# Own tokens' gate projections as native fp32 products placed among the own projections, one silu over all gates, second state in freed memory

**Profiler page.** The page is one execution under the profiler, slowest core; times in us unless marked ns, Lnnn a source line. Parts: engine busy times, 40 slices in busy tenths (PEclk is TensorE's granted clock), DMA queues, the critical chain, the costliest instruction groups (busy, mean ns, idle before and its releaser), DMA issues. The chain is left out here.

```text
span 378.7 us, 6065 instructions; the slowest of 8 cores (369.8 to 378.7 us)
## 1 busy us (share of the span) xinstructions
PE 327.9 (87%) x2168; PEld 261.3 (69%) x2168; DVE 260.3 (69%) x465; ACT 194.3 (51%) x366; POOL 130.4 (34%) x179
## 2 busy tenths in 40 slices
PE   1558799999999999999967989876678799999994
PEld 1557577776777677777745865443553799999993
DVE  2559996899889956997997725977627456444424
ACT  2455555349544484339832636533536476655541
POOL 4357342213130223114733523311013166555530
PEclk9969999999999999999998996988899899999999
DMA  6992311040000091004300142000698446553201
GB/s 188 300 311 83 112 17 14 0 168 0 1 2 0 14 270 50 3 0 72 41 0 0 23 135 104 10 0 3 193 314 319 146 142 201 188 172 107 57 0 55
DMA packets 21157, 36.11 MB, mean 95 GB/s; under 512 B 4488, under 2 KB 6280, under 8 KB 20616
## 3 DMA queue, kind: packets, MB, share of 16 engines
q1 hardware_dynamic: 19016, 34.42, 29.0%
q0 software_dynamic: 2112, 1.31, 2.7%
HBM read 32.12 MB, written 4.92 MB: 98 GB/s over the span
## 5 line engine op out<-in xcount | busy, mean ns | idle before, releaser
L1032 PE MATMUL pj<-xt_hi,w_hi 128*128 128x256 f32 (+4 forms) x240 | 90.6, 378 | 11.4 <-ACT dt_heads L638 6.0
L1034 PE MATMUL pj<-xt_hi,w_lo 128*128 128x256 f32 (+4 forms) x240 | 82.2, 343 | 0.0
L1033 PE MATMUL pj<-xt_lo,w_hi 128*128 128x256 f32 (+4 forms) x240 | 82.0, 342 | 0.0
L1032 PEld LDWEIGHTS pj<-xt_hi,w_hi 128*128 128x128 f32 (+1 forms) x240 | 45.8, 191 | 22.1 <-issue 11.0
L600 ACT ACTIVATE raw<-pj 128x512 f32<-128x512 f32 (+1 forms) x46 | 23.4, 509 | 62.6 <-PE pj L1034 62.3
L1033 PEld LDWEIGHTS pj<-xt_lo,w_hi 128*128 128x128 f32 (+1 forms) x240 | 46.0, 192 | 8.2 <-issue 3.7
L1034 PEld LDWEIGHTS pj<-xt_hi,w_lo 128*128 128x128 f32 (+1 forms) x240 | 45.8, 191 | 5.8
L794 DVE SCALAR_TENSOR_TENSOR even_blocks<-raw,scan_vectors,even_blocks 128x256 f32<-128x256 f32 (+1 forms) x84 | 47.6, 629 | 0.1
L794 DVE SCALAR_TENSOR_TENSOR odd_blocks<-raw,scan_vectors,odd_blocks 128x512 f32<-128x512 f32 x54 | 38.3, 771 | 0.1
L1628 PE MATMUL gu_ps<-xt_hi,gu_w_hi 128*128 128x256 f32 x128 | 36.2, 283 | 0.9 <-DVE xt_lo L1545 0.9
L1630 PE MATMUL gu_ps<-xt_hi,gu_w_lo 128*128 128x256 f32 x128 | 36.2, 283 | 0.0
(11 more groups left out here) (224 smaller groups left out, 695.7 us busy)
## 6 DMA issues: line engine op xcount, KB each, us to landing
gu_w_raw<-in_w_gate SPq DMA_DIRECT2D x16, 256.0 KB, 3.9
gu_w_raw<-in_w_up SPq DMA_DIRECT2D x16, 256.0 KB, 4.2
dn_w_raw<-rotated_dram SPq DMA_DIRECT2D x16, 256.0 KB, 2.8
u_tiles<-in_u SPq DMA_DIRECT2D x3, 1024.0 KB, 9.5
odd_blocks<-in_w_in SPq DMA_DIRECT2D x10, 256.0 KB, 10.3
odd_blocks<-in_w_out SPq DMA_DIRECT2D x2, 1024.0 KB, 6.6
odd_blocks<-in_w_down SPq DMA_DIRECT2D x8, 256.0 KB, 7.2
rotated_dram<-odd_blocks SPq DMA_DIRECT2D x8, 256.0 KB, 2.9
```

Source lines behind the costliest of these rows:

```text
L1032: nc.tensor.matmul(dst, w_hi[:, n, k, 0:m], hi[:, k], start=(k == 0), stop=False)
L1033: nc.tensor.matmul(dst, w_hi[:, n, k, 0:m], lo[:, k], start=False, stop=False)
L1034: ins = nc.tensor.matmul(dst, w_lo[:, n, k, 0:m], hi[:, k], start=False, stop=(k == KD - 1))
```

**Timings so far.**

| | before |
|---|---|
| median of 3 runs | 382.64 us |
| profiled execution, its own time | 380.55 us |
| span of its slowest core (core 6) | 378.7 us |
| TensorE busy (matmul) | 327.9 us, 87% |
| VectorE busy | 260.3 us, 69% |
| ScalarE busy | 194.3 us, 51% |
| GpSimd busy | 130.4 us, 34% |
| products of all projections (L1032 to L1034), x240 each | 90.6, 82.0 and 82.2 us busy |

**Task.**

```python
zxbcdt = u @ in_proj_w.T                       # u: layer-normed, 2048 x 512
z, xBC, dt_raw = jnp.split(zxbcdt, [D_INNER, D_INNER + CONV_DIM], axis=-1)
xBC = silu(conv4(xBC) + conv_b)                # causal, per channel
x, B, C = jnp.split(xBC, [D_INNER, D_INNER + D_STATE], axis=-1)
dt = softplus(dt_raw + dt_bias)
y = chunked_scan(x, dt, -exp(A_log), B, C) + x * D
yg = y * silu(z)                               # the gate: z is 1024 channels
yn = yg * rsqrt(mean(yg * yg) + EPS) * norm_weight
x1 = residual + yn @ out_proj_w.T
...                                            # feed-forward with Hadamard transforms
```

**Patch.** The own tokens' normed x is copied once more, in plain fp32 (`own_x`), while block 3 runs. A gate tile is then four native fp32 products of the raw weights with `own_x`; the high and low parts of the gate weights, and the waits on them, are gone. Tiles 0 to 5 follow the own projections 5 to 10 one by one, tiles 6 and 7 come directly after the last of them, and the turn of the two PSUM banks is recounted. ScalarE copies each gate tile as it is and, after the convolution's silu, takes one silu over all 128x2048 gates. The second state lies behind the buffer of the first time-step rows, in memory that the first four gate weight tiles held, so GpSimd waits for four gate tiles before it writes there. The two buffers of decays stay as they were.

```diff
--- before.py
+++ after.py
@@ -36,6 +36,7 @@
 NI = INTER // P
 EPS = 1e-5
 KROWS = 102
+Z_AFTER = 5
 HCOLS = DI // 2
 SRC0, TGT0 = 64, 96
 
...
@@ -230,7 +231,8 @@
         assert 2 * (SM + HCOLS) <= 2 * DI and TB >= 2 * OWN and GRP * GP * Q <= NSL * (HALO + TB)
         scanmask = sb("scanmask", [P, OWN])
         csp = sb("cs_parts", [NH, 3, OWN], BF16)
-        states = [state, sb("state_next", [P, DI])]
+        states = [state[:], own_mem[:, 2048 + DI:2048 + 2 * DI]]
+        own_x = sb("own_tokens", [P, KD, OWN])
         dl = sb("decay_lhs", [P, 2, GRP, P], BF16)
         assert 2 * OWN == 512
 
...
@@ -301,7 +303,13 @@
 
         def turn(b, n):
 
-            return PI0[b] + 2 * b + n + ((n > AFTER_DT) + (n > AFTER_SUM) if b < NBK else 0)
+            return PI0[b] + 2 * b + n + ((n > AFTER_DT) + (n > AFTER_SUM) if b < NBK else max(0, n - Z_AFTER))
+
+        Z_AMONG = NR - Z_AFTER + 1
+
+        def z_turn(t):
+
+            return turn(NBK, Z_AFTER + t) + 1 if t < Z_AMONG else turn(NBK, NR) + 2 + t - Z_AMONG
 
         def bank(b, n):
             return pj[turn(b, n) % 2]
...
@@ -476,7 +484,6 @@
                 pool.wait_ge(tail_done, CI0[NBK])
                 pool.wait_ge(decayed, NBK)
                 pool.wait_ge(head_done, CI0[NBK + 1])
-                pool.wait_ge(z_lo, TI)
                 chain.wait(pool)
                 c4 = chunks(work[0][hi, :])
                 nc.gpsimd.tensor_tensor(chunks(work[1][hi, :]), c4[:, :, Q - 1:Q].broadcast_to([NH, NCH, Q]), c4,
...
@@ -528,16 +535,11 @@
                         src = a["c_dr"]
                         for k in range(2):
                             pool.dma_start(dr[:, k], src.unsqueeze(1).broadcast_to([P, GRP, src.shape[1]])).then_inc(setup, 16)
-                    if b == NBK and i < TI:
-                        pool.wait_ge(z_hi, i + 1)
-                        n = own_slot(i)
-                        nc.gpsimd.tensor_tensor(w_lo[:, n], z_raw[i // HALF][:, i % HALF], r32(w_hi[:, n]), ALU.subtract)\
-                            .then_inc(z_lo, 1)
                     if b == NBK and i == 7:
                         own_decays()
 
             pool.wait_ge(xnt_ps, KD * (NBK + 1))
-            pool.wait_ge(z_lo, TI)
+            pool.wait_ge(z_done, HALF)
             pool.wait_ge(w_lo_done, NM)
             pool.wait_ge(x_rows, SI0[NBK])
             for m in xdt_mem:
...
@@ -559,7 +561,7 @@
                     pool.wait_ge(m_last_done, j)
                 else:
                     pool.wait_ge(added, NBK)
-                nc.gpsimd.tensor_tensor(heads(states[1 - j % 2][:]), heads(states[j % 2][:]),
+                nc.gpsimd.tensor_tensor(heads(states[1 - j % 2]), heads(states[j % 2]),
                                         sm[j % 2][:, S_ALL:S_B].unsqueeze(2).broadcast_to([P, NH, HD]),
                                         ALU.mult).then_inc(o_decayed, 1)
 
...
@@ -579,6 +581,8 @@
 
                 if b >= 2 and k == 0:
                     act.wait_ge(proj_ps, PI0[b - 1])
+                if b == NBK:
+                    nc.scalar.activation(own_x[:, k, :], xt_bank(b, k)[:, 0:OWN], ACT.Copy).then_inc(own_x_done, 1)
                 nc.scalar.activation(xt_hi[b % 2][:, k, 0:ALL[b]], xt_bank(b, k)[:, 0:ALL[b]], ACT.Copy).then_inc(xt_hi_done, 1)
 
             def evacuate(b, i):
...
@@ -660,6 +664,13 @@
                     if i == 9:
                         silu(b, C_B, SPLIT)
             b = NBK
+
+            def copy_z(t):
+
+                act.wait_ge(rot_out, 16 * ROT_CHUNKS)
+                act.wait_ge(z_done, t + 1)
+                nc.scalar.activation(z[:, t, :], pj[z_turn(t) % 2][:, 0:OWN], ACT.Copy).then_inc(z_copied, 1)
+
             for i in range(1, len(TILES[b]) + 1):
                 evacuate(b, i - 1)
                 take_rotated(b, i)
...
@@ -670,12 +681,8 @@
                     nc.scalar.activation(work[2][:], work[1][:], ACT.Exp, scale=-1.0).then_inc(o_u, 1)
                 if i % 2 == 0 and i // 2 - 1 < SUB[b - 1]:
                     copy_b(b - 1, i // 2 - 1)
-                if i <= TI:
-
-                    t = i - 1
-                    act.wait_ge(z_in[t // HALF], 16)
-                    act.wait_ge(proj_ps, PI0[b] + t + 1)
-                    nc.scalar.activation(w_hi[:, own_slot(t)], z_raw[t // HALF][:, t % HALF], ACT.Copy).then_inc(z_hi, 1)
+                if i >= Z_AFTER:
+                    copy_z(i - Z_AFTER)
                 if i == 9:
 
 
...
@@ -683,14 +690,6 @@
                     nc.scalar.activation(work[2][:], work[0][:], ACT.Exp).then_inc(ecs_ready, 1)
                     act.wait_ge(gap_ready, 1)
                     nc.scalar.activation(work[1][NH:P, :], work[1][NH:P, :], ACT.Exp).then_inc(decay_ready, 1)
-            z_banks = [pj[(turn(b, len(TILES[b])) + 1 + t) % 2] for t in range(TI)]
-
-            def copy_z(t):
-
-                act.wait_ge(rot_out, 16 * ROT_CHUNKS)
-                act.wait_ge(z_done, t + 1)
-                nc.scalar.activation(z[:, t, :], z_banks[t][:, 0:OWN], ACT.Silu).then_inc(z_copied, 1)
-
             def copy_small(j):
                 act.wait_ge(sm_ps, j + 1)
                 if j >= 2:
...
@@ -719,18 +718,14 @@
                     nc.scalar.activation(em[j % 2][:, r, :], d_ps[n % 2], ACT.Exp).then_inc(dec_exp, 1)
 
 
-            copy_z(0)
-            copy_z(1)
+            for t in range(Z_AMONG, TI):
+                copy_z(t)
             silu(b, C_C, SPLIT + 2)
-            copy_z(2)
-            copy_z(3)
             silu(b, SPLIT + 3, NR - 1)
-            copy_z(4)
-            copy_z(5)
+            act.wait_ge(z_copied, TI)
+            nc.scalar.activation(z[:], z[:], ACT.Silu).then_inc(z_gated, 1)
             act.wait_ge(added, NBK)
             copy_small(0)
-            copy_z(6)
-            copy_z(7)
             decays(0)
             act.wait_ge(silu_done, 2 * NBK + 2)
             o_split = 0
...
@@ -747,7 +742,7 @@
                 for t in range(o_split, o_split + O_SHARE[j]):
                     act.wait_ge(o_in[t // HALF], 16)
 
-                    act.wait_ge(z_done, max(1, t - (NM - TI) + 1))
+                    act.wait_ge(proj_ps, PI0[NBK + 1])
                     nc.scalar.activation(flat(w_hi[:, out_slot(t)]), o_raw[:, t, :], ACT.Copy).then_inc(o_hi, 1)
                 o_split += O_SHARE[j]
             act.wait_ge(o_hi, TI)
...
@@ -972,7 +967,7 @@
                     dve.wait_ge(o_st_ps, j + 1)
                     dve.wait_ge(o_decayed, j + 1)
                     for h in range(2):
-                        half = states[1 - j % 2][:].rearrange("p (g a d) -> p a g d", a=2, d=HD)[:, h]
+                        half = states[1 - j % 2].rearrange("p (g a d) -> p a g d", a=2, d=HD)[:, h]
                         ins = nc.vector.tensor_tensor(half, pj[h][:].rearrange("p (g d) -> p g d", d=HD), half, ALU.add)
                     ins.then_inc(state_done, 1)
                     times_dt(j + 1)
...
@@ -989,7 +984,7 @@
                 dve.wait_ge(yd_done, GRP * (j + 1))
                 dve.wait_ge(skip_ready, TI)
                 if j == 0:
-                    dve.wait_ge(z_copied, TI)
+                    dve.wait_ge(z_gated, 1)
                 nc.vector.tensor_tensor(by_half(yj), y_ps[:].rearrange("p (k h t) -> p h k t", h=2, t=Q),
                                         by_half(skip[:, :, j * Q:(j + 1) * Q]), ALU.add).then_inc(y_done, 1)
 
...
@@ -1115,12 +1110,28 @@
                                            start=(s == 0), stop=(s == SUB[b] - 1))
                 ins.then_inc(st_done, 1)
 
+            def z_tile(t):
+                pe.wait_ge(z_in[t // HALF], 16)
+                pe.wait_ge(own_x_done, KD)
+                if t == 0:
+                    pe.wait_ge(tap_done, CI0[NBK] + Z_AFTER - 1)
+                elif t == Z_AMONG:
+                    pe.wait_ge(tap_done, CI0[NBK] + NR)
+                else:
+                    pe.wait_ge(z_copied, t if t < Z_AMONG else t - 1)
+                dst = pj[z_turn(t) % 2][:, 0:OWN]
+                for k in range(KD):
+                    ins = nc.tensor.matmul(dst, z_raw[t // HALF][:, t % HALF, k, :], own_x[:, k, :], start=(k == 0), stop=(k == KD - 1))
+                ins.then_inc(z_done, 1)
+
             pe.wait_ge(ident_in, 16)
             for k in range(KD):
                 transpose_norm(0, k)
             for b in range(NBK + 1):
                 for i in range(len(TILES[b]) + 1):
                     project(b, i)
+                    if b == NBK and i >= Z_AFTER:
+                        z_tile(i - Z_AFTER)
                     if b < NBK and i == 2:
                         if b == 0:
                             pe.wait_ge(consts_in, 3 * 16)
...
@@ -1145,20 +1156,8 @@
                         rotate(b, i)
 
 
-            b, last = NBK, len(TILES[NBK])
-
-            def z_tile(t):
-                pe.wait_ge(z_lo, t + 1)
-                if t < 2:
-                    pe.wait_ge(tap_done, CI0[b] + last - 1 + t)
-                else:
```

(13 more changed lines are left out.)

**Outcome.** The edit saved 1.6% of the run time.

The changed kernel takes 376.67 us (median of 4 runs, 375.89 to 377.75), against 382.56 us (381.16 to 383.92) for the kernel before: a ratio of 0.9842, 95% interval 0.9808 to 0.9876, or 5.9 us of the medians. In the profiled execution its slowest core is core 0, with a span of 374.1 us.

What follows compares the result with a forecast made beforehand. TensorE was taken to set the pace: 6.4 us saved less 4.3 us given back is 2.1 us, plus 1.2 us from the Exp load, 3.3 us earlier: 379.2 us, range 376.2 to 381.8.

Steps and rivals of the forecast that it cites:

- A native gate tile costs 1.72 us, a compensated one 1.44 us: Gate tiles on TensorE: four native products of 256 columns each, so eight tiles add 2.2 us.
- Six tiles fill two holes of 2.66 and 3.86 us: TensorE between own projections: filled holes, faster state products and a bank wait save 8.6 us, less 2.2, so 6.4 us.
- 4.3 us are given back: TensorE ahead of the first chunk's front: idle while ScalarE copies gates 6 and 7 before the convolution's silu.
- The decay differences come 2.1 us earlier: Net at TensorE up to the decay differences: 6.4 us saved, 4.3 us given back.
- The Exp table load moves under the front: ScalarE: the load, formerly behind the last gate copy, runs while the front is computed, worth another 1.2 us.
- the gate silu of about 2 us: ScalarE: one silu over all gate tiles fits under the first chunk's front.
- Nothing changes further on: After the first chunk's exponential: four chunks follow serially, so nothing downstream swallows the 3.3 us.
- VectorE's relief counts for nothing: Eight GpSimd subtractions and eight ScalarE weight copies dropped help VectorE, but TensorE sets the order: counted as nothing.
- The slower rival: Projections wait for evacuations, ScalarE 0.8 us late at six pairs, silu chain 5 us later: 384.5 us; slower outcome 0.07.

Runs made afterwards that it cites:

- block 4 filled: The kernel before, with unread products added after own projections 6 and 8, 4.3 us of TensorE work, nothing moved: 379.45 and 378.90 us.

**Why the prediction had the direction right and the gain too small.**

The forecast was 3.4 us faster, 379.2 us; the kernel became 5.9 us faster, 376.67 against 382.56 us. The main cause is TensorE's granted clock, through the placement of the gate tiles. Before, TensorE fell to 1.2 GHz around its waits in the own tokens' block and behind its wait for the first decay exponential, and on most cores the products that everything waits for then ran at half speed. The number that shows it: the kernel before, nothing moved, with 5.8 us of unread products put into those two places, took 378.43 against 383.10 us, a ratio of 0.9865, where the change has 0.9842. That is 1.35 of 1.58 per cent. And placement is the part of the change that does it. Stages are counted here from VectorE's first instruction on the own tokens' time-step, in one profiled execution each, as medians of eight cores: with the new places but the old compensated arithmetic and all subtractions, the first out-projection product came after 84.9 us, as in the changed kernel (84.8 us; 91.1 us before), while native tiles without subtractions in the old places gave 87.9 us. By this measure the kernel with the unread products shows less, 88.4 us; but six of its cores had a half-speed spell at the start of the block, ahead of the first unread product, where one core of the kernel before and one of the changed kernel had it, and its two cores without came at 85.0 and 85.1 us.

- **A native gate tile costs 1.72 us, a compensated one 1.44 us.** Right: the last two gate copies start 1.72 us apart.
- **Six tiles fill two holes of 2.66 and 3.86 us, and a slow pair of state products returns from 3.50 to 1.88 us.** Right: no state product waits any more and each pair takes 1.88 us. This was the one place where the forecast priced half speed.
- **4.3 us are given back, TensorE idle ahead of the first chunk's front (its first small products) for the silu.** Right: 4.27 us.
- **The decay differences come 2.1 us earlier.** Wrong: 0.5 us (48.0 for 48.5 us). On five cores the clock falls during the wait of 4.27 us, on three about 1 us behind it, so that front and state product take 4.7 to 5.6 us in the changed kernel and not the 3.2 us that stood in the kernel before. The forecast carried the wait and not what runs behind it.
- **The Exp table load moves under the front, 1.2 us more, and the gate silu of about 2 us fits there too.** The mechanism is right: the silu takes 1.89 us, the load starts at 224.20 us and the exponential only at 227.06 us, when TensorE's differences are there. The exponential begins 2.0 us earlier (48.4 for 50.5 us), not 3.3 us, for the reason above.
- **Nothing changes further on.** This is the step that sized the forecast too small. Of the 6.3 us that the medians gain up to the first out-projection product, 2.0 us are there at the first exponential. Another 2.6 us come between it and the first chunk's turn into channels: that took 7.6 us on core 6 before and takes 5.0 us now, since the second chunk's front no longer runs at half speed, and its 32 row products take 1.10 and not 1.84 us. The last 1.7 us come behind that. Most of it lies between the last chunk's turn into channels and the out-projection, 6.1 us before and 4.8 us now, again TensorE's clock: the one core of the kernel before without a spell there took 4.8 us, the one core of the changed kernel with it 6.1 us.
- **VectorE's relief counts for nothing.** Right where the gate tiles set the pace: with the subtractions put back it is 36.7 us from the first state product to the front, as without. Yet that kernel took 378.42 and 380.17 us, and there the first subtraction fell on VectorE's last tap of block 3 (2.87 for 0.75 us), earlier than it stood in the kernel before. Without new places the relief counts: native gates in the old ones gave 379.4 and 380.3 us.
- **The slower rival, one bank each for projections and gates.** It did not come: TensorE shows no idle time between projections and gates. Its price of 384.5 us was a little high for its own terms; 379.2 us and 5 us are 384.2 us.

How much the order is worth at full clock is not shown. The two cores of the kernel before whose early half-speed spell only filled a wait of TensorE, and which had none at the first exponential, reached the first out-projection product after 84.7 us, the eight cores of the changed kernel after 83.7 to 85.6 us. So the new order is about as long as the old one where the old one was hurt least. But the changed kernel still ran its front at half speed, which costs it 1.5 to 2.4 us (4.7 to 5.6 us for 3.2 us). It is the time of the slowest core that counts, and six of eight were slowed before.

Two more things stay open: why a spell of half speed at the start of the block, 1.4 to 1.5 us each time, falls on one core in one kernel and on five or six in another that runs the same instructions up to there (in the kernel with the subtractions back, where it falls on all eight, a wait of 2.9 us in place of 0.8 us stands ahead of it); and whether the rest between 0.9865 and 0.9842 is order or clock, as their intervals overlap.

**What to carry to other kernels.**

Before costing a move in microseconds of work, compare the cores of the same execution stage by stage from a common point: where cores with one program differ by 3 to 8 us, read the granted clock of each stage, and read the fast core first: how much of the gap is not the order's but the clock's shows there. Independent TensorE work belongs into the waits of the critical chain, and a wait's price includes the products behind it; a filler of unread products is a cheap way to measure that price. Work that is put back to test a theory must stand where it stood: eight subtractions released one semaphore too early cost 2.1 us ahead of the stage that they were to test. A wait that is only moved takes its half-speed spell with it, as the 4.27 us ahead of the front do here.

**What the runs showed of the hardware.**

- Unread work made a kernel faster: 5.8 us more of TensorE products, in two places where TensorE waited, 4.7 us less time (378.43 against 383.10 us).
- The sum of time at half speed says little. Over 100 us around these stages the compensated gates in the new places had a median of 17 us per core at half speed and the changed kernel 14 us, with 84.9 and 84.8 us to the out-projection; the kernel before with both places filled had 14 us too, and 88.4 us to the out-projection; the kernel before had 19 us. Its cores 1 and 3 had 14 us, 7 of them where TensorE was waiting anyway. Where the spell lies decides.
- At the wait of 2.00 us for the first exponential, or up to 1.5 us behind it, the clock fell on five of eight cores of the kernel before, and with block 4 filled on all eight, up to 1.7 us behind it; with 0.57 us of that wait left, it fell on none. At the two waits of about 1.6 us in block 4, with native gates in the old places, it fell on none either. Between cores of one execution the fall came or stayed away at the same wait, which the forecast had not reckoned with.
- Three 128x256 VectorE instructions that take 1.34 us took 3.58 us while GpSimd did two subtractions of 128x512, and one of 128x512 took 2.87 us in place of 0.75 us with one such subtraction within it.
